# Local attention's softmax: the exponentials read the score banks directly, and ScalarE takes their sums

### What is the reference?

```python
q = l2norm(q) * qs                     # 8 heads of 64, sequences of 64
k = l2norm(k) * ksc
q, k = rotary_xpos(q, k)               # q * cos * scale + rotate_half(q) * sin * scale; k with 1 / scale
sim = einsum('bhwid,bhwjd->bhwij', 8.0 * bq, bk)
sim = where(mask, -finfo.max, sim)     # causal within the window of 64
attn = softmax(sim, axis=-1)
out = einsum('bhwij,bhwjd->bhwid', attn, bv)
x = x + out @ wo
```

### Which lines change?

DVE's reduction now writes the negated maximum, and its subtraction is gone. ACT takes eight exponentials instead of one, one for each head of the tile: each reads 64 columns of a bank, takes that head's negated maximum as its bias, writes its part of `Pf`, and puts the sum of its results into `fs`. DVE's sum is gone. The factor 8 of the scores, which was the exponential's scale, is put into the rotary table of the queries. The next tile's scores wait for the exponentials where they waited for the subtraction.

```diff
 # PE, att_tile
-                    need(A["sb"], j)
+                    need(A["e"], j)
...
 # ACT, att_tile
-                    need(A["sb"], j + 1)
-                    act.activation(Pf[:, p, :, :, :], Pf[:, p, :, :, :], ACT.Exp, scale=F_SCALE).then_inc(A["e"], 1)
+                    need(A["m"], j + 1)
+                    need(A["pt"], j - 1)
+                    for e in range(2):
+                        for c in range(4):
+                            last = act.activation(Pf[:, p, c, e, :], bank[5 + e][:, c * SEQ:(c + 1) * SEQ], ACT.Exp,
+                                                  bias=fm[:, p, c, e:e + 1],
+                                                  accum_out=fs[:, p, c, e:e + 1])
+                    last.then_inc(A["e"], 1)
...
 # DVE, att_tile
-                    need(A["pt"], j - 1)
-                    dve.tensor_reduce(fm[:, p, :, :].rearrange("p c e -> p e c"), sv, AX.X, ALU.max).then_inc(A["m"], 1)
-                    need(A["m"], j + 1)
-                    dve.tensor_tensor(Pf[:, p, :, :, :].rearrange("p c e k -> p e c k"), sv,
-                                      fm[:, p, :, :].rearrange("p c e -> p e c")[:, :, :, None]
-                                      .to_broadcast([P, 2, 4, SEQ]), ALU.subtract).then_inc(A["sb"], 1)
+                    dve.tensor_reduce(fm[:, p, :, :].rearrange("p c e -> p e c"), sv, AX.X, ALU.max,
+                                      negate=True).then_inc(A["m"], 1)
...
                     need(A["e"], j + 1)
-                    dve.tensor_reduce(fs[:, p, :, :], Pf[:, p, :, :, :], AX.X, ALU.add).then_inc(A["su"], 1)
-                    need(A["su"], j + 1)
                     dve.reciprocal(fr[:, p, :, :], fs[:, p, :, :]).then_inc(A["r"], 1)
...
 # tables
-    rot = np.stack([cos * scale, cos / scale, sign * sin * scale, sign * sin / scale], 1).astype(np.float32)
+    rot = np.stack([F_SCALE * cos * scale, cos / scale, F_SCALE * sign * sin * scale, sign * sin / scale], 1).astype(np.float32)
```

More of the change, by code:

```diff
@@ L280, in build @@
                  "v": "v_psum", "ve": "v_sbuf", "f": "qkT_psum", "fe": "qkT_sbuf",
-                 "s": "f_scores", "m": "f_max", "sb": "f_shifted", "e": "f_exp", "su": "f_sum",
+                 "s": "f_scores", "m": "f_negative_max", "e": "f_exp",
                  "r": "f_rec", "pn": "f_probs", "pt": "f_probsT_psum", "pte": "f_probsT_sbuf",
```

### What does the profiler show before the change?

One profiled execution on the slowest core, in us unless ns is written; L12 is line 12 of the kernel. 1 busy time (PEld: TensorE's weight loads), 2 busy tenths in 40 slices (PEclk: granted clock), 3 DMA queues, 4 the chain that ended last, 5 costly groups with the idle time before them and its releaser, 6 DMA issues.

```text
span 1209.4 us, 32596 instructions
## 1 busy us (share of the span) xinstructions
PE 1124.5 (93%) x11224; PEld 984.4 (81%) x11224; DVE 1018.3 (84%) x2256; ACT 672.0 (56%) x1315; POOL 730.1 (60%) x920
## 2 busy tenths in 40 slices
PE   6899999999999999997899999979959999999797
PEld 5799999999999999995787777757747777777586
DVE  3899999999999999985888888848758888888596
ACT  2555555555555655553666666733336666666432
POOL 4455445555545555545888888831248888888234
PEclk8999999999999999998999999989989999999999
DMA  9300000000001000001111111100011111111001
GB/s 214 81 2 0 0 0 0 0 0 0 0 0 41 0 0 0 2 1 30 30 28 29 28 27 27 23 24 28 1 37 29 30 26 30 27 27 22 6 18 53
DMA packets 75045, 27.88 MB, mean 23 GB/s; under 512 B 56883, under 2 KB 72925, under 8 KB 74846
## 3 DMA queue, kind: packets, MB, share of 16 engines
q1 hardware_dynamic: 73244, 26.53, 9.7%
q10 hardware_dynamic: 1730, 0.43, 0.2%
HBM read 12.30 MB, written 2.10 MB: 12 GB/s over the span
## 4 chain that ended last, share of the span: by engine, by line
PE 70%; DVE 17%; issue 7%; ACT 2%; POOL 1%; DMA 1%; DVEq 1%; ACTq 0%; SPq 0%; POOLq 0%
PE bank L562 9%; PE bank L491 7%; PE bank L448 6%; PE bank L609 5%; PE bank L466 5%; PE bank L645 5%; PE bank L569 5%; PE bank L592 4%; PE bank L482 4%; PE bank L577 3%; PE bank L585 3%; PE bank L456 3%; PE bank L551 3%; DVE Pr L933 3%; DVE mx L930 2%
## 5 line engine op out<-in xcount | busy, mean ns | idle before, releaser
L1267 POOL TENSOR_TENSOR Pr<-Pr,rc 128x512 f32<-128x512 f32 x128 | 133.1, 1040 | 219.1 <-DVE rc L940 219.1
L737 ACT ACTIVATE PTh<-bank 128x512 fp32r<-128x512 f32 x128 | 76.4, 597 | 171.8 <-PE bank L456 171.8
L491 PE MATMUL bank<-Bm,YT 128*128 128x128 f32 x1024 | 137.5, 278 | 5.8 <-ACT YT L753 4.6
L466 PEld LDWEIGHTS bank<-KT,QP 128*128 128x128 f32 x1024 | 133.6, 191 | 10.8
L448 PE MATMUL bank<-KT,Am 128*128 128x128 f32 x1024 | 136.7, 278 | 0.5 <-ACT KT L726 0.5
L491 PEld LDWEIGHTS bank<-Bm,YT 128*128 128x128 f32 x1024 | 124.3, 192 | 13.9 <-ACT YT L753 12.5
L466 PE MATMUL bank<-KT,QP 128*128 128x128 f32 x1024 | 134.9, 275 | 0.0
L448 PEld LDWEIGHTS bank<-KT,Am 128*128 128x128 f32 x1024 | 126.0, 194 | 0.9 <-ACT KT L726 0.9
L746 ACT ACTIVATE Pr<-Pr 128x512 f32<-128x512 f32 x128 | 80.6, 629 | 47.8 <-DVE Pr L933 45.5
L795 ACT ACTIVATE Pf<-Pf 128x512 f32<-128x512 f32 x64 | 40.4, 631 | 116.1 <-DVE Pf L1054 116.1
L930 DVE TENSOR_REDUCE mx<-bank 128x4 f32<-128x512 f32 x128 | 87.8, 686 | 18.0 <-PE bank L471 13.6
(11 more groups left out here) (174 smaller groups left out, 3150.1 us busy)
## 6 DMA issues: line engine op xcount, KB each, us to landing
VX<-V SPq DMA_DIRECT2D x128, 64.0 KB, 2.2
yc<-XC SPq DMA_DIRECT2D x64, 32.0 KB
yc<-XC SPq DMA_DIRECT2D x128, 15.8 KB
XC<-in_ctx SPq DMA_DIRECT2D x1, 1664.0 KB, 20.9
XC<-in_x SPq DMA_DIRECT2D x1, 1664.0 KB, 24.1
out<-XC SPq DMA_DIRECT2D x3, 512.0 KB, 3.2
QP<-in_L_xattn_Wkv SPq DMA_DIRECT2D x1, 1024.0 KB, 7.8
XC<-in_L_ffn_wqkv SPq DMA_DIRECT2D x2, 512.0 KB, 3.8
```

Source lines behind the costliest of these rows:

```text
L466: nc.tensor.matmul(bank[S_BANK[uu % 2]][:, i * P:(i + 1) * P], QP[:, par, b, h:h + 2, :], KT[:, par, b, :], start=(i == 0), stop=False, sk ...
L491: last = nc.tensor.matmul(bank[OUT_BANK][:, 0:DIM], YT[:, par, h, :, :], Bm[:, h, :], start=(h == 0), stop=(h == XH - 1))
L1267: pool.tensor_tensor(Pr[:, uu, :, :], Pr[:, uu, :, :], rc[:, uu, :, None].to_broadcast([P, 4, KEYS]), ALU.mult).then_inc(s_pn, 1)
```

### How long did it take before?

| what | value |
|---|---|
| median of 3 runs | 1215.11 us (1211.36 to 1220.27) |
| the profiled execution, its own time | 1211.18 us |
| its span in the profile | 1209.4 us |
| granted TensorE clock, mean | 0.984 |
| PE (matmul) busy | 1124.5 us, 93% |
| DVE busy | 1018.3 us, 84% |
| POOL busy | 730.1 us, 60% |
| ACT busy | 672.0 us, 56% |
| exponential of the local attention, L795 | 64 x 0.631 us, first at 575.2, last at 1126.0 us |
| idle of ACT just before it | 116.1 us, all for the subtraction on DVE, L1054 |

### Faster or slower?

Slower: a run takes 3.6% more time than it did.

| | kernel before | changed kernel |
|---|---|---|
| median, us | 1214.05 (1211.36 to 1220.27, 4 runs) | 1257.95 (1254.22 to 1266.24, 4 runs) |
| ratio to before | | 1.0363, 95% interval 1.0323 to 1.0403 |
| span of the profiled execution, us | 1209.4 | 1255.1 |
| DVE busy, us | 1018.3 | 936.6 |
| ACT busy, us | 672.0 | 783.1 |

The change is 44 us slower. The turns in the last line are the distances between the starts of the first square on ACT; the body of the program's loop holds four turns, and two of the four are longer. The 7.65 us of the changed kernel and the 7.04 us of the kernel before are called the short turns here. The cross attention before has not moved: PE's first projection of the local attention starts at 559.0 us before and at 560.4 after. Its last score product starts at 1123.2 before and 1168.8 after. So the time was lost in the local attention.

What follows compares the result with a forecast made beforehand. The prediction took a loop between engines in the local attention as the bound: 5.03 us plus 2.56 us of exponentials, 7.59 against PE's 7.0. At 0.58 us a tile, 64 tiles add 37 us: 1252 us, range 1206 to 1290.

Steps and rivals of the forecast that it cites:

- PE's stream sets the pace before: Local attention before the change: PE busy 135.9 of 140 us, one tile every 7.0 us, so PE's own stream rules.
- Relieving VectorE is worth little by itself: Local attention: DVE loses subtraction (0.69 us) and sum (0.68 us) a tile, worth little while PE sets the pace.
- A loop and not a full ScalarE: Local attention: ACT's eight exponentials lie on a loop between engines, 7.59 us against 7.0, overtaking PE by 0.58 a tile.
- Which loop: Queries' and keys' copy 1.02 us, scores and maximum 2.04, then 0.05 and four ACT steps 1.92: 5.03 us plus exponentials.
- The price of one exponential: ACT's eight exponentials of 64 elements with bias and sum: estimated 0.32 us each, 2.56 us for eight.
- The period and the sum over tiles: Local attention: present period 7.0 us, loop 7.59 us; 0.58 us a tile makes 37 us on 64 tiles.
- The other side: Sums free, eight exponentials 0.9 to 1.0 us, loop 6.0 us, kernel 1203 us; chance of faster by over 1% 0.13.

### Why was the prediction right, and where its steps were off?

The forecast was 1252 us, slower, and the kernel took 1257.95 us, 3.6% more than before (interval 3.2 to 4.0%).

**The main cause.** In each turn of the pipeline every engine works once through its list, for one tile. ScalarE's eight exponentials with bias and sum take 2.34 us of a turn, where one exponential took 0.53 us up to the next step (from 987.11 us to the first square below). They lie on a loop of waits: ScalarE's copy of the transposed probabilities, PE's output product and scores, VectorE's maximum, ScalarE's exponentials, two squares and the values' copy, and the next copy of the probabilities. Besides the exponentials this loop has 5.31 us, so it is 7.65 us and passes PE's own pace of 7.04 us. (Two of every four turns are longer; 7.65 and 7.04 us are the short turns after and before.)

```profile
987.64 0.58 ACT L799 ACTIVATE XC<-bank 128x512 f32<-128x512 f32 x1
```

With the sums alone put back on VectorE the eight took 1.59 us, the loop came to 6.90 us, under PE's pace, and the kernel took 1215.20 us, the time of before (ratio 0.9994, 0.9957 to 1.0031). That run gives VectorE 0.68 us of work a tile back and is still 43 us faster.

**PE's stream sets the pace before: right.** Before, from 986 to 994 us, the chain that ended last is PE's own work but for 1.7%:

```profile
by line: PE bank L562 39.6%; PE bank L609 13.5%; PE bank L569 11.1%; PE bank L592 10.9%; PE bank L577 8.7%; PE bank L585 7.8%; PE bank L551 7.8%; PE bank L616 3.7%; PE bank L544 2.7%; issue 1.7%; PE bank L601 0.1%
```

**Relieving VectorE is worth little by itself: right as far as the runs go.** The changed kernel, where VectorE's busy time fell by 82 us, can't show it, as the loop holds it up. The run with the sums put back can: there VectorE has lost only the subtraction of 0.69 us a tile, and the time is that of before. The single run that also leaves out the bias took 1207.1 us, beside 1210.92 to 1226.63 us of the kernel before; its turns have a mean of 7.21 us against 7.23. A gain of some tenths of a per cent is thus possible and not shown.

**A loop and not a full ScalarE: right, and shown.** One spare copy of 128x512 in each turn, about 0.48 us, cost nothing at the end of ScalarE's list, where it waits for the maximum (1254.96 us), and 33 us between exponentials and squares (1290.58 us). ScalarE's busy time in the first of these was 125.8 of 140 us and the kernel did not feel it. At the threshold it holds too: with two of the eight sums read out and VectorE summing as before, the loop was 7.09 us, 0.05 us over PE's short turns, and the kernel took 1.0026 times the time of before (0.9994 to 1.0058). A cost in proportion to the readouts would have made 1.0091.

**Which loop: off.** The prediction closed it through the copy of transposed queries and keys and the scores, and counted 5.03 us besides the exponentials; the probabilities' copy came only as something that PE also waits for. The trace after shows the binding loop through the probabilities' copy and the output product on PE, 5.31 us besides the exponentials. The predicted one is there too, with 7.43 - 2.34 = 5.09 us, only 0.22 us shorter: a spare copy ahead of the queries' and keys' copy cost 17 us (1275.36 us), about its 0.50 us less those 0.22, on 64 tiles.

**The price of one exponential: total nearly right, parts wrong.** The prediction gave each 0.32 us, from 0.11 us of spacing without sum and about 0.21 us for putting a sum out. Measured are 0.293 us in three parts. The eight without bias and sum lie 0.113 us apart, as predicted. The bias by partition adds 0.09 us (0.203 us apart), which the prediction put at nothing. The readout of the sum adds 0.094 us (2.34 less 1.59, by eight), less than half of what it was given. On the bias, the Trainium skill's page "ScalarE: Activation LUTs", section "What ACT_TABLE_LOAD costs", says that each pointer operand of one value to a partition adds about 93 ns to an activation; by that rule the bias is worth what the spacing shows here, 0.09 us, and the mean records differ by 0.078 us (330 against 252 ns).

**The period and the sum over tiles: nearly right, by luck in part.** The prediction took 7.0 us for the present period and 7.59 us for the loop. The mean of four turns was 7.23 us before and 7.83 us after, so both were about 0.24 us short, and the difference came out: 0.58 us a tile forecast (7.59 less 7.0 is 0.59), 0.60 us measured. The loop itself came near for a like reason: the eight exponentials were 0.22 us too dear (2.56 against 2.34 us) and the rest 0.28 us too cheap (5.03 against 5.31 us). That 1252 us lies within 6 us of the measured time rests on these two pairs of errors. The 44 us lie as follows. From the first tile's first square to the last tile's are 31 turns in each layer, 222.3 and 222.6 us before, 242.1 and 242.3 us after, 39.5 us more together. The stretch between the layers, from the last of these squares to the next layer's first, went from 103.7 to 108.2 us, 4.5 us more; what in it grew was not traced.

**The other side did not happen.** To stay under PE's pace the eight would have had to fit in 7.04 - 5.31 = 1.73 us, or 0.216 us each. Exponentials with bias alone do (0.199 us each), exponentials with bias and sum don't (0.293). By the parts measured, exponentials with sum and without bias would come to 0.113 + 0.094 = 0.207 us and just fit. That is an estimate; no run has them. By it the loss takes the bias and the sum together.

### What carries over to other kernels?

Work taken from an engine that does not set the pace and given to one with idle time is judged by the loop it joins, not by busy shares: add up the loop from copy to scores to maximum and back, and compare it with the pace. Here ScalarE could take a copy of about 0.48 us a turn for nothing at one place of its list and at full price at another. Splitting one activation by head costs three times over: the short instruction (0.113 us here), its bias by partition (0.09 us) and its sum (0.094 us), where one exponential over all heads took 0.53 us. Here a second loop lay only 0.22 us behind the first, so by this sum shortening the first alone would gain no more than that a turn; no run tried it. That second loop closed at a transposition which writes into a bank that ScalarE's copy of queries and keys has to empty first, 0.30 us ahead of the scores that need the copied data (1032.85 and 1033.15 us in the run with the spare copy ahead of that copy). Such a reuse of a bank belongs in the sum.

### What was not expected of the hardware?

- A sum from an activation is a second instruction in ScalarE's stream, with a record of 217 ns on average, of which only 0.094 us count in the spacing.
- ScalarE's records grow behind a run of short instructions without a pause, while the spacing stays: the probabilities' copy of 128x512 lasts 0.60 us before and 0.67 us after, started 0.48 us behind the step ahead of it both times, and the exponentials' own records grow from 0.31 to 0.35 us within one run of eight. With the bias left out the square right behind the eight lasts 0.68 us, and after a pause of 0.44 us the copies last 0.60 us again. A mean duration is therefore no measure of what a step costs here; the distance between starts is. Why the records grow was not tried.
